# TensorE's order within a slot of relative-position attention: transposes of probabilities last

### What does this kernel compute?

```python
D_MODEL = 192; NHEAD = 12; HEAD_DIM = 16; MAX_REL = 16
qkv = x @ qkv_w.T + qkv_b
...
attn_scores = jnp.einsum('bhtd,bhsd->bhts', q, k)
rel_pos = jnp.clip(rng[None, :] - rng[:, None], -MAX_REL, MAX_REL) + MAX_REL
rel_emb = rel_pos_emb[rel_pos]
rel_scores = jnp.einsum('bhtd,tsd->bhts', q, rel_emb)
attn = jax.nn.softmax((attn_scores + rel_scores) * scale, axis=-1)
out = jnp.einsum('bhts,bhsd->bhtd', attn, v)
out = out.transpose(0, 2, 1, 3).reshape(Bx, Tx, D_MODEL)
return out @ out_w.T + out_b
...
h = h + _L0_attn_ref(_layernorm(h, axis=-1), ...)
```

### What was edited?

In TensorE's list, the transposes of the probabilities of slot k, with the two waits ahead of them (for the exponentials of head k, and for the copy that frees the PSUM bank), move from the start of the slot to its end. The other engines' lists, all buffers and all semaphores stay.

```diff
             def slot(b, r, k, now, before, ahead, ahead2):
-                if now:
-
-                    pe.wait_ge(s["p_ready"], b * NH + k + 1)
-                    copied(pe, b, k - 2)
-                    for t in range(2):
-                        for c in range(TC):
-                            last = nc.tensor.transpose(
-                                psum[:, T0 + k % 2, t * T + c * P:t * T + (c + 1) * P],
-                                prob[:, k % RING, c, t * P:(t + 1) * P], ident[:, :])
-                    last.then_inc(s["pT_psum"], 1)
                 if k in (0, 4) and now:
                     scores(b, r, k // HG + 1)
...
                     projected(0, wq, 0)
                     projected(1, wq, 1).then_inc(s["qk_psum"], 1)
+                if now:
+
+                    pe.wait_ge(s["p_ready"], b * NH + k + 1)
+                    copied(pe, b, k - 2)
+                    for t in range(2):
+                        for c in range(TC):
+                            last = nc.tensor.transpose(
+                                psum[:, T0 + k % 2, t * T + c * P:t * T + (c + 1) * P],
+                                prob[:, k % RING, c, t * P:(t + 1) * P], ident[:, :])
+                    last.then_inc(s["pT_psum"], 1)
```

### Where does the old version spend its time?

The page is one execution under the profiler, slowest core; times in us unless marked ns, Lnnn a source line. Parts: engine busy times, 40 slices in busy tenths (PEclk is TensorE's granted clock), DMA queues, the critical chain, the costliest instruction groups (busy, mean ns, idle before and its releaser), DMA issues.

```text
span 793.3 us, 16601 instructions
## 1 busy us (share of the span) xinstructions
PE 713.3 (90%) x5032; PEld 577.8 (73%) x5032; DVE 427.9 (54%) x1562; ACT 417.6 (53%) x1227; POOL 103.7 (13%) x106
## 2 busy tenths in 40 slices
PE   2989888669999999999999999999875999999896
PEld 1767656447777777777777777777644999999796
DVE  4236636366677667766676667666754233333231
ACT  1333342028788678766877687767853333333210
POOL 5777778000000000000000000000000000000000
PEclk9979889669999999999999999999996999999956
DMA  7333331011222122112211221122281000000000
GB/s 190 80 79 79 93 78 41 20 41 48 57 60 50 45 55 62 46 45 53 63 47 45 52 65 46 45 53 64 48 348 79 21 20 20 27 23 21 31 0 5
DMA packets 75680, 46.45 MB, mean 59 GB/s; under 512 B 59680, under 2 KB 73088, under 8 KB 75392
## 3 DMA queue, kind: packets, MB, share of 16 engines
q1 hardware_dynamic: 71040, 36.61, 16.6%
q0 software_dynamic: 4608, 9.44, 5.1%
HBM read 30.33 MB, written 15.61 MB: 58 GB/s over the span
## 4 chain that ended last, share of the span: by engine, by line
PE 86%; DVE 5%; ACT 4%; issue 2%; DMA 1%; POOL 1%; ACTq 0%; SPq 0%; DVEq 0%
PE psum L1103 13%; PE psum L1263 9%; PE psum L1124 9%; PE psum L1066 9%; PE psum L1273 8%; PE psum L1094 7%; PE psum L1226 6%; PE psum L1111 6%; PE psum L1169 4%; PE psum L1314 3%; PE psum L1156 3%; PE psum L1063 2%; PE psum L1046 2%; PE psum L1231 2%; ACT r_sb L543 1%
## 5 line engine op out<-in xcount | busy, mean ns | idle before, releaser
L522 ACT ACTIVATE prob<-prob,smin 128x256 f32<-128x256 f32 x384 | 189.8, 500 | 0.0
L812 DVE CUSTOM_DVE_ANT_0 prob<-psum,near 128x256 f32<-128x256 f32 x384 | 140.8, 420 | 12.8 <-PE psum L1094 12.8
L1124 PE MATMUL psum<-ident,prob 128*128 128x128 f32 x768 | 116.2, 275 | 2.6 <-ACT prob L522 1.7
L826 DVE COPY late<-psum 128x512 f32<-128x512 f32 x96 | 66.4, 692 | 83.6 <-PE psum L1124 81.3
L1124 PEld LDWEIGHTS psum<-ident,prob 128*128 128x128 f32 x768 | 91.6, 141 | 20.4 <-ACT prob L522 8.5
L522 ACT ACTIVATION_READ_ACCUMULATOR prob<-prob,smin 128x1 f32 x384 | 74.2, 193 | 0.0
L612 ACT ACTIVATE late<-psum 128x512 f32<-128x512 f32 x48 | 28.7, 597 | 82.8 <-PE psum L1263 82.8
L1066 PE MATMUL psum<-shared,ident 128*128 128x192 f32 x320 | 70.7, 376 | 0.0
L531 ACT ACTIVATE late<-psum 128x512 f32<-128x512 f32 x96 | 56.3, 586 | 25.6 <-PE psum L1124 25.3
L1273 PE MATMUL psum<-shared,late 128*128 128x192 f32 x384 | 65.1, 326 | 1.4 <-DVE h L922 1.4
L1066 PEld LDWEIGHTS psum<-shared,ident 128*128 128x128 f32 x320 | 60.2, 217 | 8.5 <-issue 8.5
(11 more groups left out here) (158 smaller groups left out, 1116.9 us busy)
## 6 DMA issues: line engine op xcount, KB each, us to landing
rel_terms<-r_sb SPq DMA_DIRECT2D x48, 252.0 KB, 2.0
near<-rel_terms SPq DMA_DIRECT2D x384, 24.0 KB, 1.8
near<-in_win SPq DMA_DIRECT2D x1, 3840.0 KB, 16.1
out_y<-h SPq DMA_DIRECT2D x16, 192.0 KB, 2.0
shared<-in_wout SPq DMA_DIRECT2D x1, 2880.0 KB, 12.5
shared<-in_w SPq DMA_DIRECT2D x1, 768.0 KB, 5.1
shared<-in_w SPq DMA_DIRECT2D x1, 576.0 KB, 6.1
late<-in_ids_r SPq DMA_DIRECT2D x1, 512.0 KB, 4.1
```

Source lines behind the costliest of these rows:

```text
L522: ins = act.activation(prob[:, m, c, :], prob[:, m, c, :], ACT.Exp, bias=smin[:, m, c:c + 1], scale=-1.0, accum_out=rsum[:, g, c, hg:hg + 1])
L812: last = dve.tensor_tensor_reduce(prob[:, m, c, :], psum[:, S0 + hg, c * T:(c + 1) * T], rel[:, g, c, hg, REL_AT[c]:REL_AT[c] + T], 1.0, B ...
L826: dve.tensor_copy(pT[:, k // HG, k % HG, :, :] .rearrange("p s t -> p (s t)"), psum[:, T0 + k % 2, :])\
L1124: last = nc.tensor.transpose(psum[:, T0 + k % 2, t * T + c * P:t * T + (c + 1) * P], prob[:, k % RING, c, t * P:(t + 1) * P], ident[:, :])
```

### How long did it take before?

| | |
|---|---|
| median of 3 executions | 795.39 us (794.85 to 811.52) |
| the profiled execution's own time, and its span | 795.14 us, 793.3 us |
| TensorE busy (PE) | 713.3 us, 90% |
| weight loads (PEld) | 577.8 us, 73% |
| VectorE busy (DVE) | 427.9 us, 54% |
| ScalarE busy (ACT) | 417.6 us, 53% |
| share of the chain that ended last | PE 86%, DVE 5%, ACT 4%, issue 2% |
| transposes of probabilities, L1124 | 768, 116.2 us busy, 275 ns each |
| copies of them on VectorE, L826 | 96, 692 ns each, 83.6 us idle before |
| copies of them on ScalarE, L531 | 96, 586 ns each, 25.6 us idle before |
| masking of the third group of qT, L839 | 0.42 us |

### What did the forecast say?

The prediction took TensorE to bound the attention. Added standing of 6.2 us per element, times 14 full elements, gave 87 us, less a few where old waits vanish: 880 us, range 850 to 908.

### Faster or slower?

The changed kernel takes 952.31 us (median of 4 runs, 950.13 to 954.22), the kernel before 801.19 us on the same chips (4 runs, 794.85 to 811.52). By these medians it is slower by 151 us. The profiled execution took 953.14 us, with a span of 951.3 us.

A forecast was written before the change was run, and what follows sets the result against it.

The forecast's parts named there:

- The main cause, which was foreseen: In each slot: ScalarE and VectorE copy transposes out first (0.6 to 0.7 us), now between one slot's work and the next.
- The stands: TensorE's added standing between slots in the attention: 6.2 us per element, 87 us over 14 full elements.
- Ahead of the projection of slot 2: Slot 1 to 2: TensorE waits for transposes, their copy, o_sb and r_sb; standing about 1.6 us, 1.25 more.
- ahead of that of slot 3: Slot 2 to 3: VectorE's transpose copy, masking and kT copy; standing about 1.6 us instead of 0.5, 1.1 more.
- before the terms of slot 6: Slot 4 to 6: 4.0 us of VectorE work through the statistics starts later; TensorE stands 2.2 us more.
- in slot 7: Slot 7 waits for the copy of slot 6's transposes and oT (0.69 and 0.41 us): 1.1 us more.
- The small rest: Slots 4 and 8 and the terms of slot 1: about 0.5 us per element.
- Nothing is added or removed: TensorE's attention work is only reordered, each slot's transposes going behind its other work; no size given.
- The rival named: Attention: copies fit beside other TensorE work, idle 0.8 us per element won back, about 785 us; over 2% faster: chance 0.02.

### Why was the prediction wrong?

The prediction was 880 us in a range of 850 to 908; the kernel takes 952.31 us. The direction was right, the size was not.

**The main cause, which was foreseen.** TensorE's new order puts a slot's transposes behind the slot's other work, while ScalarE and VectorE still wait for the transposes before they serve that other work. Each of them runs its list strictly in order, so results that are ready lie waiting, and TensorE then stands for them. TensorE's idle time in the main stretch of the attention rose from 17.1 to 105.5 us. That it is the copies' place and not the late transposes is shown by the kernel in which the two engines' copies of probabilities were moved to the end of their slots as well: with TensorE's order as changed it took 824.45 us, and idle time in that stretch fell to 40.6 us. The Trainium skill says the same of the queues in "PSUM — Partial Sum Buffer", section "Engine vs sequencer instructions": ScalarE's and VectorE's are strictly first in, first out. The trace agrees: ScalarE sat 2.57 us before a copy of transposed probabilities while two results whose copies came later in its list got finished.

**The stands, term by term.** They were forecast as 6.2 us per element, 87 us over 14 elements, and 88.4 us more idle time was measured, with another 7.6 us in the entry into the attention, which the prediction left out. Ahead of the projection of slot 2, 1.6 us of standing were forecast and 1.45 to 1.53 measured; ahead of that of slot 3, 1.6 and 1.53; before the terms of slot 6, 2.2 more and 2.26; in slot 7, 1.1 more and 1.20. The small rest, scores and terms of slots 0, 4 and 8, was put at 0.5 us; the waits for VectorE's sums alone grew by (12.6 - 1.8) / 14 = 0.8 us.

**The step that failed.** "Nothing is added or removed", and a sum made of standing times alone: it took TensorE's busy time as fixed. The same 3010 matmuls took 410.7 us instead of 360.5, and the granted clock of the stretch went from 1.00 to 0.90. These 50.2 us are the larger part of the miss of 72. The half clock sets in at the end of the stand of 2.26 us before the terms of slot 6 or up to 2.6 us behind it, in 13 elements of 13 that have this stand. Three kernels show that this stand is its cause:

| | time | TensorE idle in the main stretch | clock there | TensorE busy there, above the kernel before |
|---|---|---|---|---|
| changed kernel | 952.31 us | 105.5 us | 0.90 | 50.2 us |
| transposes last in slots 4 to 6 alone (the stand of 2.26 us kept, those of 1.5 us gone) | 863.42 us | 55.7 us | 0.96 | 19.2 us |
| transposes first in slots 4 to 6 alone (the stand of 2.26 us gone, those of 1.5 us kept) | 853.17 us | 60.1 us | 1.00 | 4.6 us |
| changed kernel, the stand of 2.26 us filled with 18 useless transposes | 910.22 us | 77.5 us | 0.99 | 11.8 us without the filling |

With the filling the terms start no sooner, and the kernel is 42 us faster: 36.6 us of it in the main stretch of the attention, which is the price of the clock by itself, and the rest mostly in the parts ahead of it, which vary from run to run. The Trainium skill describes such a case in "TensorE: Matmul & The Clock Gate", section "HAM oscillation — how this bites in real kernels": a kernel there waits about 3 to 5 us for a DMA between short groups of matmuls, and starts every group at the half rate. The trace agrees that a wait in each turn of a loop brings the half rate back in each turn, and shows it with a shorter one, of 2.1 to 2.4 us for VectorE. It shows in the matmuls themselves: 32 of the kernel's input transposes, most of them right behind the stands of slots 6 and 7, have a median of 421 ns, and 299 ns before. This is the line of these transposes in the changed kernel (instruction, count, shortest/median/longest ns, first and last start):

```profile
L1191 PE MATMUL psum<-ident,xn x32: 272/421/476, 156.9 to 679.7; 128*128 128x128 f32 x32
```

and in the kernel before:

```profile
L1201 PE MATMUL psum<-ident,xn x32: 272/299/476, 145.0 to 536.6; 128*128 128x128 f32 x32
```

**The rival named.** That the copies would still fit beside other work, because ScalarE and VectorE are busy only two thirds of the stage, did not happen: a free engine does not help when the head of its list is waiting. VectorE was idle 281.6 us ahead of its copies of probabilities, against 83.6.

**The rest of the miss.** The profiled execution has 11.9 us more in its first stretch, where the two kernels do not differ. 50.2, 7.6 and 11.9 us, with the 88.4 foreseen, make the 158.0 between the two profiled executions to 0.1 us. The medians lie 151 us apart.

### What carries over to other kernels?

Moving work within one engine's list changes which of its results come first, so the consumers' lists must be moved with it: price a reordering by following each consumer's list in its own order, past the wait at its head. Then price TensorE's stands twice, once as idle time and once as clock: here a stand of 2.26 us in each element halved the clock for some 7 us behind it, and stands of 1.5 us, though more in sum, did not. Where such a stand can't be removed, useless work in it can pay: 18 transposes per element took 42 us off.

### What did the runs show of the hardware?

The price of one stand in clock depends on the work around it. Where TensorE had few other stands (transposes last in slots 4 to 6 alone), that of 2.26 us was followed by the half clock in ten of 13 elements, 34.1 us in all, and busy time rose by 19.2 us. Where stands of 1.2 to 1.5 us surrounded it (transposes last in all slots), the half clock followed in all 13, and with 10.2 us at the end it made 105.8 us and 50.2 us more busy time. How the chip comes to this is not shown. The two partial orders do not add up: with the transposes last in slots 4 to 6 alone the main stretch is 57.8 us longer than before, with them last in all other slots 47.6 us, 105.4 in sum, and with the full change 138.6. Of the 33.2 us between, 26.4 are busy time.

The part ahead of the attention's pipeline varies from run to run, with equal work, and TensorE's rate varies with it. It took 170.04 us with TensorE busy 130.86 us in the kernel before, 181.93 us with 140.77 us in the changed one, and 190.57 us in the 840.31 us execution of the kernel with all copies last. Ten matmuls of the embedding, which the change leaves alone, took 1.89 us at 22.46 us in the kernel before:

```profile
22.46 1.89 PE L1066 MATMUL psum<-shared,ident 128*128 128x192 f32 x10
```

In the changed kernel ten of the same kind still took 3.57 us at 43.86 us:

```profile
43.86 3.57 PE L1066 MATMUL psum<-shared,ident 128*128 128x192 f32 x10
```

The granted clock reads 1.00 at both places, so in the first 50 us these durations show the rate and the clock on record does not. The kernel before itself spread from 794.48 to 817.12 us. A difference of 10 us between two single executions of this program therefore says nothing of a change.
